# A graph network's second layer: all column one-hots of the dense tiles on ScalarE

## The edit

ScalarE makes all four column one-hots: four squares instead of three, and one Relu over 128x3136 instead of 128x2352 elements. VectorE's comparison and its semaphore `col_ready` go.

```diff
--- before.py
+++ after.py
@@ -30,7 +30,7 @@
 GE = P * T
 W = 2
 WIDE = 4
-ACT_TILES = 3
+ACT_TILES = WIDE
 RING = 4
 AHEAD = 3
 TP = T - WIDE
@@ -1096,7 +1096,7 @@
 
     names = ("l1_dve l1_tables hotT_ready same_ready gathered mult1 red1 silu_ready n_hi n_res n_mid n_lo "
              "summed total_ready rowf_ready row_ready scatters_begun "
-             "half_hi half_lo mask_ready col_ready squared col_ready_act place_ready wide_done acc_added").split()
+             "half_hi half_lo mask_ready squared col_ready_act place_ready wide_done acc_added").split()
     q = {n: sem(n) for n in names}
 
     in_sems = {n: [sem(f"{n}{s}") for s in range(2)] for n in ("e8_in", "drow_in", "srow_in", "win_in")}
@@ -1215,14 +1215,6 @@
                     v.tensor_tensor(part_of(s, 2), msg_res[:, :, :], part_of(s, 1),
                                     ALU.subtract).then_inc(q["n_lo"], 1)
 
-                def columns(g, s):
-                    need(v, q["wide_done"], g - 1)
-                    for w in range(WIDE - ACT_TILES):
-                        last = v.tensor_scalar(
-                            hot_col[s][:, w, :, :].rearrange("p a b -> p (a b)"),
-                            iota_col[:, :], src_col[:, bass.ds(g, 1), w], None, ALU.is_equal)
-                    last.then_inc(q["col_ready"], 1)
-
                 def place(g, s):
 
                     need(v, q["wide_done"], g - 1)
@@ -1267,8 +1259,6 @@
                         rows_to(g - 2, s)
                     if ahead or g >= 1:
                         place(g - 1, 1 - s)
-                    if ahead or g >= 1:
-                        columns(g - 1, 1 - s)
                     if ahead or g + 1 < G:
                         same_source(g + 1, 1 - s, use if s == 0 else use + 1)
                 each(v, G, body, head=4, tail=2)
@@ -1276,7 +1266,6 @@
                 low(G - 1, 1)
                 half_low(G - 1, 1)
                 place(G - 1, 1)
-                columns(G - 1, 1)
                 rows_to(G - 2, 0)
                 rows_to(G - 1, 1)
                 v.wait_ge(q["wide_done"], G)
@@ -1383,7 +1372,6 @@
 
                 def sum_wide(g, s):
                     pe.wait_ge(q["place_ready"], g + 1)
-                    pe.wait_ge(q["col_ready"], g + 1)
                     pe.wait_ge(q["col_ready_act"], g + 1)
                     for w in range(WIDE):
                         for part in range(2):
```

## The computation

```python
x_j = node_features[col]                       # [E, 16], col is dst
m = einsum('ei,ej,ijh->eh', x_j, edge_attr, W_msg_tp) * norm_msg_tp
m = silu(m)
m = m @ W_msg_lin * norm_lin
agg = segment_sum(m, row, num_segments=n_nodes)  # row is src: not sorted
u = einsum('ni,nh,ihk->nk', node_features, agg, W_upd_tp) * norm_upd_tp
return node_features + silu(u) @ W_upd_lin * norm_lin
```

## Baseline

| | before |
|---|---|
| median of three runs | 7,941.92 us |
| profiled execution, its own time | 7,921.12 us |
| its span in the trace | 7,919.4 us |
| TensorE matmuls, busy | 6,939.6 us (88%) |
| VectorE, busy | 6,430.9 us (81%) |
| ScalarE, busy | 4,384.0 us (55%) |
| GpSimd, busy | 5,901.0 us (75%) |
| granted TensorE clock, mean | 0.984 |

### One profiled run, no edit

One profiled execution on the slowest core, in us unless ns is written; L12 is line 12 of the kernel. 1 busy time (PEld: TensorE's weight loads), 2 busy tenths in 40 slices (PEclk: granted clock), 3 DMA queues, 4 the chain that ended last, 5 costly groups with the idle time before them and its releaser, 6 DMA issues. The chain is left out here.

```text
span 7919.4 us, 188185 instructions
## 1 busy us (share of the span) xinstructions
PE 6939.6 (88%) x52125; PEld 5998.7 (76%) x52125; DVE 6430.9 (81%) x16111; ACT 4384.0 (55%) x8236; POOL 5901.0 (75%) x4872
## 2 busy tenths in 40 slices
PE   0898988988898989888886799999999999999983
PEld 0677777777777777777775799999999899999981
DVE  2788888888888888888888888888888888888874
ACT  1444444444444444444443677777777777777760
POOL 0677777777777777777775588888888888888880
PEclk9999999999999999999998899999999999999997
DMA  1111111111111111111111444444444544444432
GB/s 31 26 20 20 19 20 20 19 20 20 19 20 20 20 19 20 20 19 20 20 19 37 101 68 68 69 69 68 68 70 68 68 68 68 69 69 68 69 56 38
DMA packets 699332, 333.85 MB, mean 42 GB/s; under 512 B 422160, under 2 KB 643726, under 8 KB 699304
## 3 DMA queue, kind: packets, MB, share of 16 engines
q1 hardware_dynamic: 362920, 266.90, 13.3%
q0 software_dynamic: 336128, 66.50, 12.4%
q10 hardware_dynamic: 256, 0.13, 0.0%
HBM read 300.69 MB, written 32.35 MB: 42 GB/s over the span
## 5 line engine op out<-in xcount | busy, mean ns | idle before, releaser
L668 POOL DMA_INDIRECT xg<-gather_rows,idx x3232 | 3084.9, 954 | 1096.7 <-issue 982.5
L1421 POOL DMA_INDIRECT sums<-total,row x1616 | 2806.9, 1737 | 534.2 <-issue 424.9
L778 PE MATMUL ps_w<-W2s,hT 128*128 128x256 f32 x12928 | 2972.1, 383 | 41.3 <-DVE prod L842 41.3
L778 PEld LDWEIGHTS ps_w<-W2s,hT 128*128 128x128 f32 x12928 | 2427.9, 190 | 546.2 <-DVE prod L842 188.6
L1392 PE MATMUL ps_wide<-hot_col,placed 128*128 128x392 f32 x12928 | 2436.8, 346 | 110.5 <-ACT hot_col L1334 96.6
L1392 PEld LDWEIGHTS ps_wide<-hot_col,placed 128*128 128x128 f32 x12928 | 2316.7, 196 | 165.9 <-issue 165.0
L842 DVE TENSOR_TENSOR prod<-ps_w,xg 128x512 f32<-128x512 f32 x1616 | 1079.8, 689 | 529.3 <-DMA xg<-gather_rows,idx 338.7
L707 ACT ACTIVATE hT<-ps_h,b1c 128x512 f32<-128x512 f32 x1616 | 1016.7, 679 | 320.1 <-PE ps_h L766 319.1
L1328 ACT ACTIVATE square<-iota_col,minus_col 128x784 bf16<-128x784 int16 x1212 | 1056.4, 934 | 14.7 <-PE ps_wide L1392 14.6
L849 DVE TENSOR_REDUCE msg<-prod 128x32 f32<-128x512 f32 x1616 | 1058.7, 676 | 0.0
L1235 DVE TENSOR_TENSOR placed<-mask_r,halves 128x2048 fp32r<-128x2048 f32 x404 | 926.0, 2292 | 13.7
(11 more groups left out here) (186 smaller groups left out, 5017.2 us busy)
## 6 DMA issues: line engine op xcount, KB each, us to landing
dst_row<-dst_rows SPq DMA_DIRECT2D x404, 256.0 KB
xg<-gather_rows,idx POOLq DMA_INDIRECT x3232, 2.4
src_row<-src_rows SPq DMA_DIRECT2D x404, 128.0 KB
q_win<-q_rows SPq DMA_DIRECT2D x404, 96.0 KB, 1.9
ea<-in_edge_attr SPq DMA_DIRECT2D x404, 64.0 KB
sums<-total,row POOLq DMA_INDIRECT x1616, 3.1
e<-in_edge_attr SPq DMA_DIRECT2D x404, 32.0 KB, 1.8
q_rows<-Q SPq DMA_DIRECT2D x13, 768.0 KB, 3.5
```

Of the source, the lines that this page charges most:

```text
L668: pool.indirect_dma_start(xg[r][:, t, :], None, k.rows, bass.IndirectOffsetOnAxis(ap=idx[r][:, t:t + 1], axis=0)).then_inc(xg_in[r][t], 16)
L778: last = pe.matmul(bank[:, w, :, :].rearrange("p i o -> p (i o)"), hT[half][:, j, col:col + P], k.W2[:, j, :], start=(j == 0), stop=(j == 1))
L1421: pool.indirect_dma_start(k.sums[t], bass.IndirectOffsetOnAxis(ap=row[s][:, t:t + 1], axis=0), total[s][:, t, :], None, compute_op=ALU.add ...
```

## Expected

TensorE at 7.77 us a group and ScalarE at 7.6 plus semaphore waits were taken as the floor. Expecting 7.95 us a group, 404 x 0.2 = 80 us less, it predicted 7,865 us, range 7,785 to 7,965.

## On the chip

The kernel now needs 3.1% more time.

| | before | after |
|---|---|---|
| median (runs taken together, four each) | 7,932.61 us | 8,203.65 us |
| span of the profiled execution | 7,919.4 us | 8,189.4 us |
| TensorE / VectorE, busy | 6,939.6 / 6,430.9 us | 6,960.0 / 6,251.9 us |
| ScalarE / GpSimd, busy | 4,384.0 / 5,901.0 us | 4,984.9 / 6,171.3 us |

The changed kernel is slower: 1.031 times the time before, 95% interval 1.0249 to 1.0371. VectorE lost 179, less than the 404 x 0.622 = 251 us of its comparisons: the run of four same-source one-hots behind them takes 1.02 us now instead of 0.74. GpSimd's busy time, whose work the diff does not touch, grew by 270.3 us, and the span by 270.0 us.

What follows compares the result with a forecast made beforehand.

Steps and rivals of the forecast that it cites:

- the loop: Landing, totals, columns, silu, squares, VectorE, long scatter, landing, in two groups; shut by ScalarE's landing wait, 2.24 us a group.
- GpSimd as the engine that sets the pace: Second layer before the change: four scatters with issue, 4 x (1.736 + 0.30) = 8.15 us of a group's 8.16.
- ScalarE's added work of 1.7 us: One more square, 0.93 us, and a third more Relu, 0.75 us, a group; ScalarE's 2.24 us wait takes it up.
- the loop stayed shut with the same scatter: Slower case: 1.7 - 0.6 = 1.1 us more in two groups, 220 us, 8,160 us; slower by over 1% had chance 0.16.
- VectorE's blocking run: VectorE's column and same-source one-hots, read as holding up one scatter a group; to shrink from 1.27 to 0.74 us.
- the long scatter: The one scatter in each group taking about 2.3 us, against 1.55 for most; expected done before VectorE's run.
- The saving of 0.6 us: VectorE's removed comparison, 622 ns a group, set against ScalarE's added 1.7 us in the loop over two groups.
- The hoped-for other place: A later scatter in the group would be the delayed one, and its delay could be smaller; no separate size given.
- 7.95 us a group: Second layer's expected group time after the change, as two engines close to full seldom meet without gaps.
- TensorE's floor: Second layer: TensorE's busy time, 7.77 us a group at full clock, taken as a floor along with ScalarE's.

## Looking back

### Why the prediction was wrong

The prediction had named the loop (landing, totals, ScalarE's columns and squares, VectorE, a held-up scatter, landing, in two groups), GpSimd as the engine that sets the pace, and ScalarE's added work of 1.7 us. It forecast 7,865 us, and 8,160 us if the loop stayed shut with the same scatter. That second case, the less likely one by its chances, is what came: 8,203.65 us. ScalarE's added work was 0.87 + 0.65 = 1.52 us, a little less than said.

**The main cause.** ScalarE's fourth square (0.87 us) and longer Relu (2,899 against 2,246 ns) lie between the totals (ScalarE's copy of ps_s, which waits for a landing) and VectorE's product `placed`: from totals to the end of `placed` it takes 10.98 us instead of 9.49. `placed` holds up the scatter that begins while it runs, and that scatter delays the landing for which the next totals wait. The loop spans two groups, so half of 1.49 us, 0.74 us, is added to each: 8.89 us instead of 8.14. Over the layer, where some groups fall out of step, the mean went from 8.169 to 8.838 us, and 403 x 0.669 = 270 us is the whole growth of the span (270.0 us). With one of the four squares left out the kernel took 8,031 us, 1.015 times the kernel before instead of 1.031: in groups in step with their neighbours 0.44 us a group, about half of 0.87, came back. With `placed` cut into two instructions it took 7,745 us with all of ScalarE's work in place. TensorE's longer wait for ScalarE's one-hots (212.6 us in 2,000, before 57.5) is not the cause: with `placed` cut it was 37.5 us.

**The step that failed: "VectorE's blocking run shrinks from 1.27 to 0.74 us and comes about 1.1 us later against the scatters, so the long scatter should be done before it".** The prediction took the run of column and same-source one-hots for what holds the scatter, because in the kernel before the scatter ended 0.23 us after that run. But the run followed `placed` at once, so everything kept a fixed distance to everything. The holder is `placed`, ahead of the removed comparison: the scatter ends 1.43 us after it in every kernel, and 1.43 us after its first half where it is cut in two and the first half was running. The comparison behind `placed` held no scatter in the trace before, so its removal took nothing from the loop: with an unread comparison put back there, the profiled run showed 8.91 us a group, against 8.89. (Three of its four runs took 8,144 to 8,219 us; the fourth, 7,928 us, left no trace and is not explained.) `placed` itself did not shrink, and as it came later relative to the scatters, the same scatter met more of it: it was not done before, but in 375 of 401 groups was the second of its group as before, and took 3.00 us instead of 2.25. The saving of 0.6 us that the prediction set against ScalarE's added work in the loop was therefore none.

**The hoped-for other place exists.** The prediction's 7.95 us a group meant that a later scatter would be caught. In the changed kernel's own trace, where three groups in a row had the third scatter held, a group took 7.93 us; but only 27 of 401 groups were so, and 375 had the second. The traces with `placed` in one piece agree on one sum: half of (totals to the end of `placed` + 1.43 from there to the held scatter's end + 1.86 for each scatter behind it in its group + 1.65 from the last scatter's end to the next totals). The time measured is that of groups whose neighbours have the same scatter held.

| kernel | totals to end of `placed` | held scatter | sum | measured a group |
|---|---|---|---|---|
| before | 9.49 us | second | 8.14 us | 8.14 us |
| changed | 10.98 | second | 8.89 | 8.89 |
| changed, few groups | 10.98 | third | 7.96 | 7.93 |
| comparison back, behind `placed` | 10.99 | second | 8.90 | 8.91 |
| four buffers of totals and rows | 10.99 | second | 8.90 | 8.89 |
| one square less | 10.14 | second | 8.47 | 8.44 |
| comparison back, ahead of `placed` | 11.52 | third | 8.23 | 8.19 |
| `placed` moved ahead of a wait | 8.59 | first | 8.62 | 8.66 |

What decides which scatter is caught, where more than one sum is possible, is not settled. (With the comparison ahead of `placed`, the second scatter began during the comparison in 331 of the 344 groups with the third held, and came through before `placed`.) This open choice turned two experiments against their forecast: more work ahead of `placed` made the changed kernel faster (8,010 us, third scatter), and a shorter way to `placed` did not bring it back to the time before (8,120 us, first scatter). The prediction gave an end slower by over 1% a chance of 0.16, and had for its other case only the step that failed.

**TensorE's floor** was mis-sized too: its busy time of 7.77 us a group in the kernel before was taken as one. With `placed` in halves half of the layer ran at 7.50 us a group; there TensorE was busy without a gap (1,300 of 1,300 us).

### What to carry to other kernels

Where one instruction follows another at once, a fixed distance to one is a fixed distance to both: before naming the holder, look for a stretch, or another kernel, in which the two come apart. This loop, which passes through a hold between engines, had steps and not a slope: in such a loop work out the group time for each instruction that could be caught, and expect a small shift to move the kernel from one to another. A long VectorE instruction beside GpSimd's indirect transfers can be cut: the halves of `placed` cost 2.36 us instead of 2.29 and took the changed kernel from 1.031 times the time before to 0.98.

### What the hardware showed

In the traces before and after, a scatter that began 0.01 to 0.06 us before `placed` took its usual 1.55 us, and so did the three that began 0.02 to 0.04 us after it; those that began 0.05 us after it or later waited for its end and ended 1.43 us behind that. The hold went one way only: in the changed kernel 390 of the 404 `placed` began while a scatter ran, and they took 2.29 to 2.31 us all the same. The Trainium skill, page "SBUF — State Buffer", section "Who interferes with whom", says that a VectorE instruction with two inputs in SBUF contends with a GpSimd instruction that reads SBUF, and the same page's section "Summary: rules for kernel authors" that the second one to issue blocks until the first is through. For a scatter that comes second the traces agree: `placed` reads `mask_r` and `halves`, the scatter its list of rows, and the scatter ends 1.427 us after `placed`, with a standard deviation of 0.003 us. For a `placed` that begins during a scatter they do not: its 2.29 us show no block. No run here shows the port itself.

The comparison (one input of 128x784 elements) could hold a scatter too: where it was put back ahead of `placed`, the second scatters of a group that began during it took 1.76 us instead of 1.55 (median).

Four buffers in place of two left a wait of 333 us for the same landings as it was (332): depth did not help, as GpSimd behind it set the pace.
